# A graph layer on one core: the node list joined on 128 rows, and the way back of the positions moved beside the gathers

### Which function is being tuned?

```python
x = x + _L0_conv_ref(_ln_c(x), Wc, bc)        # s = relu(cosine)**2 between all pixels of an image, then s @ (Wc x)
t = _to_tokens(x)
t = t + _L0_ffn_ref(_ln_t(t), ...)
...
h = (x_flat @ W_gat).reshape(M, HEADS, NUM_EXPERTS)
loops = jnp.arange(M)
src = jnp.concatenate([edge_index[0], loops])
dst = jnp.concatenate([edge_index[1], loops])
e = leaky_relu(a_src[src] + a_dst[dst], 0.2)
ee = jnp.exp(e - segment_max(e, dst)[dst])
alpha = ee / (segment_sum(ee, dst)[dst] + 1e-16)
agg = segment_sum(h[src] * alpha[:, :, None], dst) + b_gat
scores = _layernorm(agg, gamma, beta).reshape(M, HEADS, NUM_EXPERTS).mean(1)
# top 2 of 4 experts by score: softmax gates, out = sum over experts of g * (gelu(x W1 + b1) W2 + b2)
```

### What does the change do?

- The node list is joined on 128 rows throughout. Four stages more run in the transposed layout (10 in place of 6), and the row stages (7 in place of 11) and the decoding work on two halves of the node list, one on rows 0 to 63 and one on rows 64 to 127, with half as many columns. Stores of the joined node list are split in two.
- The node keys are formed on 64 rows from two constants for each row, which the first block computes in eight operations on columns of one or two elements; five operations replace twelve.
- The backward work on the positions moves out of `merge_nodes` to the beginning of `flow`, ahead of the images on VectorE, ScalarE and TensorE. The queue of SyncE first loads `heads` and the indices of groups 0 and 1, then waits for the positions and stores them, and then loads the images. GpSimd's constants are made in the second block.
- The gathers read the indices from `idx` itself, which holds two groups; a copy for each chunk falls away, and GpSimd issues the load of the following group's indices.
- The positions are read back, and lowered by one, after the gathers and scans.

```diff
+    NSEQ = list(range(LB, -1, -1)) + [LB + 1] + list(range(LB + 4, LB + 1, -1))
+    words = lambda t: flat(t)[:, 0:2 * W].rearrange("p (a j) -> p a j", a=2)
...
+            half_rows = lambda t, h: t[E:E + M, :].rearrange("(r h j) a -> h r (j a)", r=NR, h=2)[h]
+            for h in range(2):
+                own = slice(h * BR, h * BR + NR)
+                sp.dma_start(half_rows(n.gidx, h), words(ext[1])[own, 0, :].bitcast(I32)).then_inc(ids_out, 16)
+                sp.dma_start(half_rows(n.dstd, h), words(ext[1])[own, 1, :].bitcast(I32)).then_inc(ids_out, 16)
+                sp.dma_start(half_rows(n.stf[0:E + M, :], h), words(ext[2])[own, 0, :]).then_inc(ids_out, 16)
...
+                    if kind == "nodes":
+                        to = to.rearrange("p (k h r) -> p h k r", h=2, r=BR)
+                        fro = fro.rearrange("p (h k r) -> p h k r", h=2, r=BR)
+                    act.activation(to, fro, ACT.Copy).then_inc(a_turn, 1)
...
-            key, keyi = ext[2], ext[1][:, 0, :].bitcast(I32)
-            w0, w1 = ext[0][:, 0, :], ext[0][:, 1, :]
-            spare = ext[1][:, 1, :]
-            step(dve.memset(key[:, :, :], PADKEY))
-            step(dve.tensor_scalar(w0, posi[:, :], -float(HALF), None, ALU.add))
-            step(dve.tensor_scalar(w1, w0, 0.0, None, ALU.is_lt))
-            step(dve.tensor_scalar(spare, w0, -1.0, -1.0, ALU.mult, ALU.add))
-            step(dve.tensor_tensor(w0, w0, spare, ALU.max))
-            step(dve.tensor_scalar(w0, w0, 10.0, 2048.0, ALU.mult, ALU.add))
-            step(dve.scalar_tensor_tensor(keyi, w1, float(MIRROR >> 12), w0, ALU.mult, ALU.add))
-            step(dve.tensor_scalar(spare.bitcast(I32), w1, float(MIRROR & 4095), None, ALU.mult))
+            dist, keyi = ext[1][0:BR, 0, :], ext[1][0:BR, 1, :].bitcast(I32)
+            key = ext[2][0:BR, 0, :]
+            step(dve.tensor_scalar(dist, posi[0:BR, :], 0.5 - float(HALF), None, ALU.add))
+            step(dve.scalar_tensor_tensor(dist, dist, -1.0, dist, ALU.mult, ALU.max))
+            step(dve.tensor_scalar(keyi, dist, n.rowk[0:BR, 0:1], n.rowk[0:BR, 1:2], ALU.mult, ALU.add))
             step(dve.tensor_scalar(keyi, keyi, 12, None, ALU.logical_shift_left))
-            step(dve.tensor_tensor(keyi, keyi, spare.bitcast(I32), ALU.bitwise_or))
-            step(dve.tensor_scalar(w1, w1, -2.0, 1.0, ALU.mult, ALU.add))
-            step(dve.tensor_tensor(key[0:NR, 0, :], ext[1][0:NR, 0, :], w1[0:NR, :], ALU.mult))
-            step(dve.tensor_copy(key[0:NR, 1, :], key[0:NR, 0, :]))
+            dve.tensor_tensor(key.bitcast(I32), keyi, n.rowor[0:BR, :].to_broadcast([BR, EC]), ALU.bitwise_or)
 
             step(dve.tensor_scalar(flat(first), flat(cur), -1.0, None, ALU.mult))
-            low_rows, keys = flat(first)[0:BR, :], flat(key)[0:BR, :]
-            dve.tensor_tensor(mfirst[:, :], first[0:BR, 1, :], key[0:BR, 1, :], ALU.is_gt)
-            step(dve.tensor_tensor(flat(ext[0])[0:BR, :], low_rows, keys, ALU.max))
+            low_rows, keys = first[0:BR, :, :], key.unsqueeze(1).to_broadcast([BR, 2, EC])
+            dve.tensor_tensor(mfirst[:, :], first[0:BR, 1, :], key, ALU.is_gt)
+            step(dve.tensor_tensor(ext[0][0:BR, :, :], low_rows, keys, ALU.max))
             step(dve.tensor_tensor(low_rows, low_rows, keys, ALU.min))
...
-            for t in range(LB, -1, -1):
-                nxt = ext[0] if t == 0 else ext[2] if cur is ext[1] else ext[1]
-                marked(flat(cur)[:, 0:2 * W], flat(nxt)[:, 0:2 * W], flat(cur)[:, W:2 * W], nturn[:, t, :], 1 << t)
+            for i, t in enumerate(NSEQ):
+                nxt = ext[0] if i == len(NSEQ) - 1 else ext[2] if cur is ext[1] else ext[1]
+                marked(flat(cur)[:, 0:2 * W], flat(nxt)[:, 0:2 * W], flat(cur)[:, W:2 * W], nturn[:, i, :], 1 << t)
...
-                marked(flat(cur), flat(nxt), flat(cur)[:, EC:2 * EC], mrow[:, 0, t, :], 1 << t)
+                marked(flat(cur), flat(nxt), flat(cur)[:, EC:2 * EC], mrow[:, t, :], 1 << t)
                 cur = nxt
             decode(third[:, :, :], first[:, :, :], second[:, :, :])
             dve.wait_ge(a_turn, nodes_turned)
             cur = ext[1]
-            for t in range(LC - 1, -1, -1):
+            for t in range(LC - 5, -1, -1):
                 nxt = ext[2] if cur is ext[1] else ext[1]
-                marked(flat(cur)[0:BR, :], flat(nxt)[0:BR, :], flat(cur)[0:BR, EC:2 * EC], mrow[0:BR, 1, t, :], 1 << t)
+                marked(flat(cur)[:, 0:2 * W], flat(nxt)[:, 0:2 * W], flat(cur)[:, W:2 * W], nrow[:, t, :], 1 << t)
                 cur = nxt
-            decode(ext[2][0:BR, :, :], ext[0][0:BR, :, :], ext[1][0:BR, :, :])
+            decode(words(ext[2]), words(ext[0]), words(ext[1]))
 
             dve.memset(ones[:, :], 1.0)
             dve.tensor_reduce(rowmax[:, 0:1], second[:, 0, :].bitcast(I32), AX.X, ALU.max)
-            dve.tensor_reduce(rowmax[0:NR, 1:2], ext[1][0:NR, 0, :].bitcast(I32), AX.X, ALU.max).then_inc(v_max, 1)
+            dve.tensor_reduce(rowmax[:, 1:2], words(ext[1])[:, 0, :].bitcast(I32), AX.X, ALU.max).then_inc(v_max, 1)
             dve.wait_ge(pe_max, 1)
...
-            def unswap(cur, nxt, mask, d):
-
-                nonlocal routed
-                routed += 1
-                (a, b), (lo, hi) = pair(cur, d), pair(nxt, d)
-                m = mask.rearrange("p (g run) -> p g run", run=d)
-                dve.wait_ge(a_pos, routed)
-                dve.copy_predicated(lo, m, b)
-                step(dve.copy_predicated(hi, m, a))
-
...
-            cur = 0
-            for t in range(LC):
-                nxt = 0 if t == LC - 1 else 2 if cur != 2 else 1
-                unswap(big[cur][:, 0, :], big[nxt][:, 0, :], mrow[:, 0, t, :], 1 << t)
-                if t < LC - 1:
-                    dve.sem_inc(v_pos, 1)
-                unswap(ext[cur][0:BR, 0, :], ext[nxt][0:BR, 0, :], mrow[0:BR, 1, t, :], 1 << t)
-                if t < LC - 1:
-                    dve.sem_inc(v_pos, 1)
-                cur = nxt
-            edges_turned = begin_turn()
-            nodes_turned = begin_turn()
...
+            sp.dma_start(n.heads[:, :], n.dstd.rearrange("(g p j) a -> p g (j a)", p=P, j=W)[:, :, 0], allow_slow_non_contiguous=True).then_inc(h_in, 16)
+            for par in range(2):
+                sp.dma_start(n.idx[:, par, :], gid[par]).then_inc(i_in[par], 16)
+            sp.wait_ge(v_xpos, 1)
+            sp.dma_start(n.xpos[0:n.M, :].rearrange("(p j) a -> p (j a)", p=NR), posi[0:NR, :]).then_inc(x_out, 16)
+            sp.wait_ge(x_out, 16)
             load(0, 0)
             load(1, 1)
-            sp.dma_start(heads[:, :], n.dstd.rearrange("(g p j) a -> p g (j a)", p=P, j=W)[:, :, 0], allow_slow_non_contiguous=True).then_inc(h_in, 16)
-            sp.dma_start(idx[:, :, :], gid.rearrange("g p j -> p g j")).then_inc(i_in, 16)
-            sp.dma_start(pos[:, :].rearrange("p (b t) -> p b t", t=TW), n.xpos[1:M + 1, :].rearrange("(b p t) a -> p b (t a)", p=P, t=TW)).then_inc(p_in, 16)
...
-                    pool.indirect_dma_start(out=rows[:, c % 2, j, :], out_offset=None, in_=n.htab,
-                                            in_offset=bass.IndirectOffsetOnAxis(ap=cidx[:, c % 2, j:j + 1], axis=0)).then_inc(landed[t % IN_FLIGHT], 16)
+                    pool.indirect_dma_start(out=n.rows[:, c % 2, j, :], out_offset=None, in_=n.htab,
+                                            in_offset=bass.IndirectOffsetOnAxis(ap=n.idx[:, g % 2, c * CW + j:c * CW + j + 1], axis=0)).then_inc(landed[t % IN_FLIGHT], 16)
...
-                    pool.tensor_copy(cidx[:, c % 2, :], idx[:, g, c * CW:(c + 1) * CW]).then_inc(ci_rdy, 1)
-                    pool.wait_ge(ci_rdy, k + 1)
+                    if c == 0:
+                        if g < 2:
+                            pool.wait_ge(i_in[g], 16)
+                        else:
+                            pool.wait_ge(j_in[g % 2], 16 * (g // 2))
                     gather(g, c, 0, EARLY)
                     if c == 0:
                         pool.wait_ge(ad_in, 16 * (g + 1))
                         pool.sem_inc(ad_rdy, 1)
                     if k:
                         store_raw((k - 1) // KCH, (k - 1) % KCH)
+                    if c == 0 and 1 <= g < G - 1:
+                        pool.dma_start(n.idx[:, (g + 1) % 2, :], gid[g + 1]).then_inc(j_in[(g + 1) % 2], 16)
...
+            pool.wait_ge(p_in, 16)
+            pool.tensor_scalar(pos[:, :], pos[:, :], -1.0, None, ALU.add).then_inc(n.m_rdy, 1)
+            pool.wait_ge(n.m_rdy, NX + 1)
...
+            route_step(dve.tensor_copy(big[0][:, 0, :], posi[:, :]))
+            dve.sem_inc(v_epos, 1)
+            dve.tensor_scalar(nodes[0][0:BR, :], posi[0:BR, 0:WN], float(n.E), None, ALU.add)
+            route_step(dve.tensor_scalar(nodes[0][BR:P, :], posi[0:BR, WN:2 * WN], float(n.E), None, ALU.add))
+            dve.sem_inc(v_npos, 1)
+            ce = cn = 0
+            for i in range(LC + LA):
+                if i == LC:
```

(210 more changed lines are left out.)

194 lines of the change are left out of this document (51 added, 143 removed).

### What does the profiler show before the change?

How to read it: one execution, slowest core, us unless ns; L and a number is a source line. 1 busy time by engine, 2 the same in 40 slices (tenths; PEclk the granted TensorE clock), 3 DMA queues, 4 the chain that set the end, 5 groups by cost and what they waited for, 6 DMA issues and landing times.

```text
span 6584.1 us, 63776 instructions
## 1 busy us (share of the span) xinstructions
PE 3970.1 (60%) x19408; PEld 1326.3 (20%) x19408; DVE 3919.1 (60%) x4555; ACT 3047.5 (46%) x4006; POOL 3651.5 (55%) x3444
## 2 busy tenths in 40 slices
PE   5789881006999999999999800000000005898889
PEld 1233331002333333333333300000000001222222
DVE  8989899994555555555555488511112125667665
ACT  4788880035777777777777601000000003445444
POOL 3000000005777777777777788777777757555551
PEclk9999995557999999999999955555555557889888
DMA  1000000002222222222222233212112122222222
GB/s 67 27 21 25 20 16 9 19 6 38 46 45 45 51 40 50 47 42 46 43 53 42 45 127 121 77 27 48 28 31 44 28 64 35 65 64 66 58 60 56
DMA packets 287253, 303.36 MB, mean 46 GB/s; under 512 B 178301, under 2 KB 242024, under 8 KB 286184
## 3 DMA queue, kind: packets, MB, share of 16 engines
q1 hardware_dynamic: 145848, 226.51, 11.2%
q0 software_dynamic: 107840, 72.05, 8.2%
q10 hardware_dynamic: 33280, 1.18, 0.3%
HBM read 139.76 MB, written 140.87 MB: 43 GB/s over the span
## 4 chain that ended last, share of the span: by engine, by line
POOL 43%; issue 14%; PE 9%; DMA 4%; DVE 4%; ACT 2%; DVEq 0%; ACTq 0%; SPq 0%; POOLq 0%
POOL rows L1712 42%; PE up L1934 4%; DMA rows<-htab_d,cidx 4%; PE eacc L1914 3%; PE gb L1929 2%; ACT hid L2088 1%; ACT L2088 1%; PE eacc L1911 0%; POOL raw_d L1719 0%; DVE U L2372 0%; POOL R L1765 0%; DVE hg L2429 0%; POOL cidx L1731 0%; ACT L2074 0%; DVE T L2379 0%
## 5 line engine op out<-in xcount | busy, mean ns | idle before, releaser
L1712 POOL DMA_INDIRECT rows<-htab_d,cidx x2624 | 2955.7, 1126 | 840.5 <-issue 769.9
L2193 DVE TENSOR_TENSOR s<-rel 128x1024 f32<-128x1024 f32 (+1 forms) x720 | 803.7, 1118 | 1000.4 <-ACT rel L2021 999.0
L2021 ACT ACTIVATE rel<-gram 128x1024 f32<-128x1024 f32 (+1 forms) x1080 | 1009.2, 939 | 546.2 <-PE gram L1854 515.2
L1833 PE MATMUL acc<-s,gT 128*64 128x512 f32 (+1 forms) x4320 | 1075.7, 577 | 0.0
L1890 PE MATMUL tailsT<-ident,tails 128*20 128x128 f32 x24 | 4.6, 382 | 1614.8 <-DVE tails L2319 1614.8
L1853 PE MATMUL gram<-hl 128*128 128x512 f16 (+1 forms) x2160 | 776.6, 365 | 66.4 <-ACT rel L2021 37.5
L1854 PE MATMUL gram<-hl,lh 128*128 128x512 f16 (+1 forms) x2160 | 765.8, 360 | 0.0
L2057 ACT ACTIVATE FX<-X 128x656 f32<-128x656 f32 x32 | 24.0, 749 | 1541.8 <-DVE X L2289 1541.8
L1765 POOL DMA_INDIRECT R<-seg_d,nidx x576 | 554.2, 962 | 192.2 <-issue 165.8
L2280 DVE TENSOR_TENSOR A<-got,stg 128x328 f32<-128x328 f32 x32 | 30.3, 946 | 995.3 <-DMA got<-raw_d 995.3
L2088 ACT ACTIVATE hid<-up,b1t 128x768 f32<-128x768 f32 x384 | 345.7, 900 | 541.7 <-PE up L1934 526.6
(11 more groups left out here) (379 smaller groups left out, 5447.1 us busy)
## 6 DMA issues: line engine op xcount, KB each, us to landing
rows<-htab_d,cidx POOLq DMA_INDIRECT x2624
raw_d<-rows POOLq DMA_DIRECT2D x32, 984.0 KB, 4.1
got<-raw_d SPq DMA_DIRECT2D x32, 984.0 KB, 6.0
seg_d<-got SPq DMA_DIRECT2D x32, 984.0 KB, 3.9
tne<-tn_d SPq DMA_DIRECT2D x32, 576.0 KB, 4.7
x2e<-x_d SPq DMA_DIRECT2D x32, 576.0 KB, 5.4
out<-res SPq DMA_DIRECT2D x64, 256.0 KB
lh<-hl SPq DMA_DIRECT2D x48, 288.0 KB, 4.1
```

The costliest lines, as they stand in the source:

```text
L1712: pool.indirect_dma_start(out=rows[:, c % 2, j, :], out_offset=None, in_=n.htab, in_offset=bass.IndirectOffsetOnAxis(ap=cidx[:, c % 2, j:j ...
L1833: last = pe.matmul(acc[(par + c) % 2][j * C:(j + 1) * C, 0:w], gT[:, par, 2 * k + j, :], s2[:, u % SLOTS, j * w:(j + 1) * w], start=k == 0 ...
L2021: act.activation(rel[:, t % RELS, 0:2 * w].rearrange("p (j x) -> p j x", j=2), gram[(par + t) % 2][:, :, 0:w], ACT.Relu, scale=1.0 / SPLIT ...
L2193: dve.tensor_tensor(s2[:, t % SLOTS, 0:2 * w], rel[:, t % RELS, 0:2 * w], rel[:, t % RELS, 0:2 * w], ALU.mult).then_inc(v_s2, 1)
```

### What were the times without the change?

| | |
|---|---|
| median of 3 executions | 6563.83 us (6556.68 to 6576.4) |
| the profiled execution | 6585.88 us, its span 6584.1 us |
| VectorE, ScalarE, GpSimd, TensorE busy | 3919.1, 3047.5, 3651.5, 3970.1 us |
| chain that ended last, largest shares | GpSimd 43% (the gathers L1712 42%), issue 14%, TensorE 9% |

### What was predicted before the run?

VectorE was taken to set the end up to about 1531 us, then GpSimd's gathers to 5371 us. Terms of -190 - 21 + 27, about -185 us, gave 6378 us, with 6335 to 6420 us as the range.

### Did it help?

Run time went down by 2.8%.

The changed kernel takes 6380.47 us (median of 8 executions, 6347.27 to 6388.9) against 6560.08 us (8 executions, 6554.37 to 6576.4): a ratio of 0.9718, 95% interval 0.9699 to 0.9736, or 179.6 us less. The profiled execution took 6379.77 us, its span is 6378.0 us. From trace to trace the span fell by 206.1 us, more than the medians did; why is part of what follows.

What follows compares the result with a forecast made beforehand.

Steps and rivals of the forecast that it cites:

- the earlier first gather: Start of GpSimd's gathers: about 190 us earlier, from a shorter join and positions no longer ahead of the gathers.
- the copies of indices: GpSimd's gather stage: dropping them saves 14.3 us busy and 8.7 us of waits, entered in the sum as 21 us.
- the terms 15 + 6 + 4 - 21: Gather stage: 15 us beside predicated copies, 6 us longer beside images, 4 us loads of indices, less 21 us for index copies.
- The shorter join: VectorE ahead of the positions: cheaper node stages, decoding, keys, maximum and stores, about 60 us together.
- the shorter keys: Forming the node keys on VectorE falls from 22 to 8 us, by the widths of its operations.
- Taking the positions off the path: Ahead of the first gather: only the block's start and loads remain, 8 to 12 us, some 132 us more saved.
- The slower pace: GpSimd's gathers: 15 us allowed beside predicated copies in the first 70 gathers, 6 us for a longer stretch beside images.
- a longer stretch beside the images: GpSimd's gathers: more of them run beside the images, which start about 75 us earlier; costs 6 us.
- The experts are unchanged: The part behind the last gather: no change expected, no term in the sum.
- The lowering of the positions: Lowering the positions, which the change does after gathers and scans: costs 2 us.

### Why was the prediction right?

The main cause of the 180 us is the time of the first gather. GpSimd's 2,624 gathers are one long stage that sets the end up to 5.2 ms, and the change starts it 200.4 us earlier (1531.0 to 1330.6 us); the stage itself kept its length (3843.0 and 3847.0 us). Undoing single parts of the change bears it out: with the gathers held back behind the positions, with the node list on 64 rows, and with the copies of indices, the kernel took 92.5, 62.4 and 18.5 us more.

The forecast was 6378 us, the median 6380.47 us. The mechanism was right; that the sum came so close is luck. It took 190 us for the earlier first gather and 21 us for the copies of indices, where its own terms give 60 + 132 = 192 us and 23 us. The first gather then came 10 us earlier than in the sum, and some 16 us were lost behind the last one. The gathers' stage became 4 us longer, as the terms 15 + 6 + 4 - 21 say, but from parts that were each off, as follows.

**The shorter join was forecast at 60 us and brought 60.9 us** to the beginning of the positions. Here a comparison on VectorE costs by its columns, whether 64 or 128 rows take part (2275 ns on 64x2048, 2284 on 128x2048, 1219 on 128x1024), so half the columns on twice the rows takes little over half the time. With the node list put back on 64 rows alone, the positions began 48.6 us later, the first gather 48.4 us later, and the kernel took 6442.86 us. In that run the positions still begin 12.3 us earlier than before (1374.5 for 1386.9 us); that fits the shorter keys, which were forecast at 14 us and of which no run was made alone.

**Taking the positions off the path was forecast at 132 us and brought 139.5 us** (200.4 less 60.9) to the first gather: they begin at 1325.9 us, and the gather 4.7 us behind them rather than 144.2. Not all of this is the overlap. When the gathers alone were made to wait for the positions, the first gather came 108.2 us later and the kernel took 6472.92 us; the other 31 us are the shorter backward work (123.0 to 107 us) and the shorter way from the store of the positions to the first gather, 21.2 us before and 5.4 us in that run. What made that way long before is the reading back of the positions, for which GpSimd waited 11.47 us ahead of its first gather and which then had to be lowered by one:

```profile
1529.19 1.67 POOL L1702 TENSOR_SCALAR pos<-pos 128x576 int32<-128x576 int32 x1 [11.47 <-DMA pos<-xpos_d]
```

The change does both behind the gathers.

**The slower pace was forecast at 21 us (15 beside the positions, 6 for a longer stretch beside the images) and is 27 us**, the difference of the stage with the overlap (3847.0 us) and without it (3820.0 us, with the gathers held back behind the positions). About 12 us of it arises beside the positions: the 64 gathers from 1332 to 1432 us take 1260 ns each with 0.30 us between them, where 44 gathers beside the first image of the run without overlap take 1070 ns with 0.30 us. The timeline of the changed kernel shows how:

```profile
1389.70 0.94 POOL L1684 DMA_INDIRECT rows<-htab_d,idx  x1 [0.30 <-issue]
1390.25 2.44 DVE L2155 COPY_PREDICATED edges<-mturn,edges 128x1024 f32<-128x1024 uint8 x1 [5.38 <-ACT edges L2020]
1390.95 2.37 POOL L1684 DMA_INDIRECT rows<-htab_d,idx  x1 [0.30 <-issue]
1392.49 2.47 DVE L2156 COPY_PREDICATED edges<-mturn,edges 128x1024 f32<-128x1024 uint8 x1
1393.62 1.96 POOL L1684 DMA_INDIRECT rows<-htab_d,idx  x1 [0.30 <-issue]
```

A gather that starts with VectorE idle takes 0.94 us; one that starts during a predicated copy of 2.44 us takes 2.37 us and ends only 0.63 us after the copy. The Trainium skill, page "SBUF — State Buffer", section "Who interferes with whom", says that a VectorE instruction in a two-port mode that was issued first fully blocks GpSimd from the pair of ports that the two share, the writing of DMA descriptors included, and names `copy`, `cast` and `tensor_scalar` as operations that can enter such a mode. The trace shows such a stall, with 2.37 for 0.94 us, beside predicated copies, which that list doesn't name; that the ports are its reason was not tried.

Where the other 15 us go shows when the runs are compared gather by gather. The table has the start of a gather in the changed kernel, and how many us later it starts in the others (a second trace of the kernel before agrees within 1.3 us, at the 1,541st gather within 7 us):

| gather | change | kernel before | gathers held back behind the positions | copies of indices put back | node list on 64 rows |
|---|---|---|---|---|---|
| 1st | 1332.7 | 201.4 | 107.4 | 3.3 | 48.6 |
| 65th, the positions done in the change | 1432.9 | 191.2 | 95.2 | 3.1 | 45.0 |
| 1,541st, no scans yet in any | 3550.1 | 213.8 | 94.8 | 13.9 | 58.7 |
| 2,051st, scans caught up in all | 4390.8 | 193.0 | 80.6 | 9.6 | 60.2 |
| last | 5174.6 | 196.5 | 81.3 | 11.9 | 57.3 |

With the gathers held back, the change loses 12.2 us of its lead beside the positions and 14.2 us while the scans catch up, and hardly anything in the rest. The images end, and the scans begin, at nearly the same time in both (3773.3 and 3771.5 us). By then 20 chunks are gathered and stored with the overlap and 19 without it, so VectorE has a chunk more to catch up with, and meanwhile a gather takes longer: 1.95 us from start to start between the 1,721st and the 1,881st, 1.37 us between the 2,051st and the 2,601st. From 3800 to 4250 us (busy us with the number of instructions of TensorE, its weight loads, VectorE, ScalarE, GpSimd; then clock, DMA share, GB/s) VectorE works more in the change than without the overlap, which stands below it, and GpSimd issues eight instructions fewer:

```profile
3800.00:4250.00 450.00, 0.00 (x0) 0.00 (x0) 379.32 (x518) 44.71 (x44) 370.38 (x241) 0.50 0.36 112
```

```profile
3800.00:4250.00 450.00, 0.00 (x0) 0.00 (x0) 361.01 (x493) 42.68 (x42) 372.98 (x249) 0.50 0.34 107
```

The forecast had no term for this: gathers that run ahead of the images pay for part of their lead when the scans come. That the extra chunk is the reason is read from these traces; no run changed the scans alone.

**The copies of indices were forecast at 23 us and are worth 10 us** in the trace. Put back alone, they were busy 13.6 us with 8.8 us of waits, and the stage became 10.1 us longer, the kernel 6399.0 us. Busy time and waits on the engine that sets the end were counted in full, and about half of them were not lost. This term was mis-sized by 13 us.

The two terms, 27 us lost and 10 us saved, would make the stage 17 us longer, and it became 4 us longer. The other 13 us no run isolated. The table shows that the change gained 22.6 us on the kernel before between the 65th and the 1,541st gather, beside the images, where the forecast had a loss of 6 us for the longer stretch there; the copies account for 10.8 us of it. With the node list on 64 rows, where the images take as long as before, the gathers fall back by 13.7 us in the same stretch (these three readings are good to some 7 us). The images of the change take 57 us longer, as told below, and gathers beside slower images may be quicker; that is argued from these rows and was not tried.

**"The experts are unchanged" holds for the program, not for the time.** The part behind the last gather is 1184 us at the median of before (6560.08 less 1.8 us that the time has over the span, less 5374.6 us, the mean of the two traces) and 1201 us at the median of the change (6380.47 less 1.8 less 5177.5). So 197 us at the last gather are 180 us at the end. The lowering of the positions, 1.7 us on the way to the first of the later gathers, is part of that (forecast as 2 us). The remaining 16 us stay open: two traces of one program, the kernel before, differ by 20 us there, and the interval of the measured gain reaches from 173 to 197 us, so it can be chance, and no run was made to tell. What such differences go with is on record. From 126 us behind the last store to the end the two traces of the kernel before show (columns as above):

```profile
5500.00:6584.00 1084.00, 967.17 (x4000) 270.90 (x3998) 722.46 (x1398) 516.09 (x563) 519.66 (x559) 0.84 0.26 60
```

```profile
5501.00:6565.50 1064.50, 943.81 (x4000) 266.58 (x3998) 723.35 (x1398) 516.11 (x563) 518.17 (x559) 0.86 0.27 62
```

The other engines are busy as long in both within 1.5 us, TensorE 23 us longer at a mean granted clock of 0.84 than at 0.86. The seven executions of before beside the experiments are ordered in the same way, from 6535.71 us at a mean clock of 0.802 to 6599.72 us at 0.789.

### What carries over to other kernels?

When one engine's long run of equal operations sets the end and its length depends little on when it starts, ask of every microsecond ahead of its first operation whether that operation needs it: here 108 us of work that only a later stage reads was moved beside it, and 81 us of that reached the end. Lay out lists so that all 128 rows take part, since half the columns nearly halved an operation here (2275 to 1219 ns). When such work is put beside GpSimd's gathers, give a part of the gain back in the sum (27 of 108 us here): for VectorE's copies, beside which gathers take longer (12 us), and for later work that waits for something else and now has more to catch up with (14 us). Read the gain at the last gather, where two traces agreed to 1.2 us, before reading it at the end, where they differed by 20.

### What did the runs show of the hardware that had not been expected?

The images started 77.6 us earlier (1436.2 for 1513.8 us, the first image load) but ended only 20.5 us earlier (3757.2 for 3777.6 us, the last store into the table of tokens): their stage became 57 us longer. TensorE's waits from 1540 to 3740 us (in total, times, longest), first of before, then of the change:

```profile
PE gram L1853 <- issue: 23.4, 10, 2.5
```

```profile
PE gram L1851 <- issue: 68.3, 10, 9.0
```

Ten waits, one in about 192 us or every second image, grew from 2.3 to 6.8 us on average, 45 us in all; the other 12 us stay open. The instruction queue's row on the pages (packets, MB, share), before and after:

```profile
q8 instruction: 156, 2.56, 0.2%
```

```profile
q8 instruction: 166, 2.72, 0.2%
```

Ten packets more went with ten longer waits. Packet by packet, each of the ten waits ends 2.3 to 3.1 us after one of this queue has started, in both kernels; in the change two or three of them start within the wait or just ahead of it, before only one. The other runs bear it out: 166 packets and 68.4 us with the gathers behind the positions, 166 and 63.2 us with the copies back, 156 and 22.9 us with the node list on 64 rows, whose images lasted 2263.1 us like those of before (2263.8). The Trainium skill, page "Runtime: NRT & Kernel Launch", section "Instruction fetch mechanics", says that instructions are fetched in blocks of 16 KiB and that a taken branch to a target outside the two blocks that are held waits for the fetch of its block. The packets here are of that size (2.56 MB / 156), and the rows agree: each wait ends soon after a packet starts, and the longer waits have more packets; that a loop lying otherwise across the blocks is the reason was not tried. It cost the end nothing that the runs show, since the gathers set it.

A predicated copy of 128x1024 on the edges takes 2.43 to 2.47 us where the swapped runs are one or two elements long and 1.21 to 1.31 us from runs of four on. The comparisons of the join, on 128x2048 with the same runs, don't show it: all 18 take 2.28 to 2.29 us.
